# Copies in VectorE's softmax chains written as reductions of a one-element axis, and ScalarE's second square roots placed between roundings

**Profiler page.** The page is one execution under the profiler, slowest core; times in us unless marked ns, Lnnn a source line. Parts: engine busy times, 40 slices in busy tenths (PEclk is TensorE's granted clock), DMA queues, the critical chain, the costliest instruction groups (busy, mean ns, idle before and its releaser), DMA issues.

```text
span 1934.0 us, 31568 instructions
## 1 busy us (share of the span) xinstructions
PE 1830.8 (95%) x11740; PEld 1675.5 (87%) x11740; DVE 1455.1 (75%) x2404; ACT 855.9 (44%) x1312; POOL 832.3 (43%) x462
## 2 busy tenths in 40 slices
PE   7999999999999999998899999999999999998977
PEld 6898998989898989897798989898989899897755
DVE  2268778787878787877679787878787887877456
ACT  3435454444445454445344444544454545443332
POOL 3326354353535353536434353535353635435452
PEclk9999999999999999999899999999999999999988
DMA  4611001010101010102221010101010010102410
GB/s 155 222 44 29 36 21 42 0 64 0 64 0 64 0 64 0 53 1 92 98 82 64 0 64 0 64 0 64 0 60 3 21 42 21 44 1 82 159 50 19
DMA packets 21816, 91.26 MB, mean 47 GB/s; under 512 B 2947, under 2 KB 2947, under 8 KB 19213
## 3 DMA queue, kind: packets, MB, share of 16 engines
q1 hardware_dynamic: 21773, 90.67, 13.5%
HBM read 82.40 MB, written 8.26 MB: 47 GB/s over the span
## 4 chain that ended last, share of the span: by engine, by line
PE 81%; DVE 8%; issue 5%; DMA 2%; ACT 2%; POOL 1%; SPq 0%; DVEq 0%; ACTq 0%
PE banks L1052 23%; PE banks L1053 23%; PE banks L1054 23%; PE banks L1142 8%; PE banks L1144 4%; DVE p_sb L869 3%; DMA stage<-wq 1%; DVE v_lo L806 1%; POOL cx_lo L431 1%; DVE p_sb L877 0%; POOL wv_lo L431 0%; DVE turned L887 0%; DVE mx L814 0%; DMA stage<-wv 0%; ACT v_hi L591 0%
## 5 line engine op out<-in xcount | busy, mean ns | idle before, releaser
L469 POOL TENSOR_TENSOR pt<-p_sb,pt 125x896 fp32r<-125x896 f32 x192 | 419.3, 2184 | 337.0 <-ACT pt L616 337.0
L1052 PE MATMUL banks<-wv_hi,cx_hi 128*125 128x256 f32 x1536 | 432.0, 281 | 2.1 <-DVE v_lo L806 2.1
L1053 PE MATMUL banks<-wv_lo,cx_hi 128*125 128x256 f32 x1536 | 430.7, 280 | 0.0
L1054 PE MATMUL banks<-wv_hi,cx_lo 128*125 128x256 f32 x1536 | 430.1, 280 | 0.0
L1052 PE MATMUL banks<-cx_hi,wk_hi 128*128 128x500 f32 (+1 forms) x832 | 327.3, 393 | 8.8 <-ACT w_sb L605 4.8
L1053 PE MATMUL banks<-cx_lo,wk_hi 128*128 128x500 f32 (+1 forms) x832 | 325.1, 391 | 0.0
L1054 PE MATMUL banks<-cx_hi,wk_lo 128*128 128x500 f32 (+1 forms) x832 | 325.0, 391 | 0.0
L431 POOL TENSOR_TENSOR cx_lo<-stage,cx_hi 128x1000 fp32r<-128x1000 f32 (+2 forms) x105 | 266.2, 2565 | 56.8 <-ACT cx_hi L545 47.5
L1052 PEld LDWEIGHTS banks<-wv_hi,cx_hi 128*125 128x125 f32 x1536 | 285.0, 186 | 4.5 <-DVE v_lo L806 2.7
L475 POOL TENSOR_TENSOR w_sb<-w_sb 128x224 f32<-128x224 f32 x64 | 42.6, 666 | 568.2 <-ACT w_sb L605 568.2
L1053 PEld LDWEIGHTS banks<-wv_lo,cx_hi 128*125 128x125 f32 x1536 | 284.7, 185 | 1.3
(11 more groups left out here) (146 smaller groups left out, 3580.0 us busy)
## 6 DMA issues: line engine op xcount, KB each, us to landing
stage<-ctx SPq DMA_DIRECT2D x96, 500.0 KB, 4.4
stage<-wq SPq DMA_DIRECT2D x8, 1024.0 KB
stage<-wo SPq DMA_DIRECT2D x8, 1024.0 KB
q_dram<-qo SPq DMA_DIRECT2D x4, 896.0 KB, 8.0
o_dram<-qo SPq DMA_DIRECT2D x4, 896.0 KB, 3.5
qo<-q_dram SPq DMA_DIRECT2D x4, 896.0 KB, 4.7
qo<-o_dram SPq DMA_DIRECT2D x4, 896.0 KB, 5.8
stage<-wk SPq DMA_DIRECT2D x2, 1024.0 KB
```

Source lines behind the costliest of these rows:

```text
L469: nc.gpsimd.tensor_tensor(third_of(pt_lo, j), third(j), third_of(pt_hi, j).bitcast(F32), ALU.subtract).then_inc(p_lo_done, 1)
L1052: nc.tensor.matmul(dst, ah, bh, start=first, stop=False)
L1053: nc.tensor.matmul(dst, ah, bl, start=False, stop=False)
L1054: return nc.tensor.matmul(dst, al, bh, start=False, stop=last)
```

**Old kernel.**

| what | value |
|---|---|
| median of 3 runs | 1934.25 us (1932.22 to 1939.58) |
| the profiled execution: time, span | 1935.74 us, 1934.0 us |
| TensorE busy | 1830.8 us (95%) |
| VectorE busy | 1455.1 us (75%) |
| ScalarE, GpSimd busy | 855.9 us (44%), 832.3 us (43%) |
| mean granted TensorE clock | 0.973 |
| TensorE idle until a value subtraction of L806 | 57.0 us in 28 waits |
| chain that ended last | PE 81%, DVE 8% (L869 alone 3%), issue 5% |

**Computes.**

```python
x = x + tanh(g_xattn[0]) * xattn(layernorm(x), ctx, wq, wk, wv, wo)
x = x + tanh(g_ffn[0]) * ffn(layernorm(x), w1q, a1, b1, w3q, a3, b3, w2q, a2, b2)

def xattn(query, value, wq, wk, wv, wo):      # query (8, 56, 512), value (8, 1500, 512)
    q = (query @ wq).reshape(b, tq, 32, 128)
    k = (value @ wk).reshape(b, tk, 8, 128)   # each K/V head serves 4 query heads
    v = (value @ wv).reshape(b, tk, 8, 128)
    scores = einsum('bqhd,bkhd->bhqk', q / sqrt(128), repeat(k, 4))
    probs = softmax(scores, axis=-1)
    return einsum('bhqk,bkhd->bqhd', probs, repeat(v, 4)).reshape(b, tq, 4096) @ wo
```

**Patch.** Four places on VectorE change their instruction from a copy to a reduction, by maximum or by sum, over an added last axis of one element: the gather of the maxima, the spread of the maxima, the gather of the sums and the spread of the inverted sums. On ScalarE, the four square roots of the second layer norm no longer stand together behind the rounding of `b1_rows`: two stand ahead of it, one behind it, and one behind the rounding of `b3_rows`.

```diff
--- before.py
+++ after.py
@@ -549,12 +549,13 @@
                 act.wait_ge(use_full, n + 1)
                 nc.scalar.activation(dst, src, copy).then_inc(use_hi, 1)
 
-            def layernorm_std(i):
-                for t in range(NT):
-                    act.wait_ge(var_ready, i * NT + t + 1)
-                    nc.scalar.activation(std[0:TT, t:t + 1], std[0:TT, t:t + 1], ACT.Sqrt).then_inc(std_ready, 1)
-
-            layernorm_std(0)
+            def layernorm_std(i, t):
+
+                act.wait_ge(var_ready, i * NT + t + 1)
+                nc.scalar.activation(std[0:TT, t:t + 1], std[0:TT, t:t + 1], ACT.Sqrt).then_inc(std_ready, 1)
+
+            for t in range(NT):
+                layernorm_std(0, t)
             hi_part(L_WQ[0], W4, wq_hi[0])
             for f in range(NF):
                 take(f, xT[:, 0, f, :], banks[:, LN_BANKS[f], 0:TOK])
@@ -690,9 +691,12 @@
                 split_out(k)
             hi_part(L_FFN, HID, w1h)
             hi_part(L_FFN + 1, HID, w3h)
+            layernorm_std(1, 0)
+            layernorm_std(1, 1)
             hi_part(L_FFN + 2, HID, b1_rows, rows=LAST3 + 4)
-            layernorm_std(1)
+            layernorm_std(1, 2)
             hi_part(L_FFN + 3, HID, b3_rows, rows=LAST3 + 4)
+            layernorm_std(1, 3)
             hi_part(L_FFN + 4, 2 * len(HCH), a2h[:, 0:2 * len(HCH)])
 
             act.wait_ge(y_full, NT)
@@ -823,7 +827,8 @@
                                         ALU.max).then_inc(max_step, 1)
                 dve.wait_ge(max_step, s * CHAIN + 5)
                 for q in range(QUADS):
-                    ins = nc.vector.tensor_copy(all_mx[0:32, q * RB:(q + 1) * RB], quad_mx[q * 32:(q + 1) * 32, :])
+                    ins = nc.vector.tensor_reduce(all_mx[0:32, q * RB:(q + 1) * RB],
+                                                  quad_mx[q * 32:(q + 1) * 32, :].unsqueeze(2), AX.X, ALU.max)
                 ins.then_inc(max_step, 1)
                 dve.wait_ge(max_step, s * CHAIN + 6)
                 for q in range(QUADS):
@@ -832,7 +837,8 @@
                                             ALU.max).then_inc(max_step, 1)
                 dve.wait_ge(max_step, s * CHAIN + 10)
                 spread = turned[:, 0:R].rearrange("p (b n) -> p b n", b=RB)
-                nc.vector.tensor_copy(spread, row_mx[:, :].unsqueeze(2).to_broadcast([128, RB, 32])).then_inc(max_step, 1)
+                wide = row_mx[:, :].unsqueeze(2).unsqueeze(3).to_broadcast([128, RB, 32, 1])
+                nc.vector.tensor_reduce(spread, wide, AX.X, ALU.max).then_inc(max_step, 1)
                 dve.wait_ge(max_step, s * CHAIN + 11)
                 nc.vector.transpose(shift, turned[:, 0:R]).then_inc(shift_ready, 1)
 
@@ -866,8 +872,8 @@
 
                 dve.wait_ge(sum_step, n * SUM_CHAIN + (rows + 2))
                 for q in range(QUADS):
-                    ins = nc.vector.tensor_copy(all_rs[0:32, q * 2 * RB:(q + 1) * 2 * RB],
-                                                quad_rs[q * 32:(q + 1) * 32, :])
+                    ins = nc.vector.tensor_reduce(all_rs[0:32, q * 2 * RB:(q + 1) * 2 * RB],
+                                                  quad_rs[q * 32:(q + 1) * 32, :].unsqueeze(2), AX.X, ALU.add)
                 ins.then_inc(sum_step, 1)
 
             def sums_rows(n, rows=2):
@@ -884,8 +890,9 @@
                 dve.wait_ge(sum_step, n * SUM_CHAIN + (rows + 4))
                 nc.vector.reciprocal(row_rs[:, :], row_rs[:, :]).then_inc(sum_step, 1)
                 dve.wait_ge(sum_step, n * SUM_CHAIN + (rows + 5))
-                nc.vector.tensor_copy(turned[:, :].rearrange("p (b n) -> p b n", n=32),
-                                      row_rs[:, :].unsqueeze(2).to_broadcast([128, 2 * RB, 32])).then_inc(sum_step, 1)
+                wide = row_rs[:, :].unsqueeze(2).unsqueeze(3).to_broadcast([128, 2 * RB, 32, 1])
+                nc.vector.tensor_reduce(turned[:, :].rearrange("p (b n) -> p b n", n=32), wide, AX.X,
+                                        ALU.add).then_inc(sum_step, 1)
 
             def sums_spread(n, rows=2):
```

**Forecast.** The prediction took TensorE to bound the kernel, with gaps in the attention loop where it waits for VectorE's value roundings. A gain of 75 + 8 + 3.5 - 4 = 82 us gave 1852 us, range 1841 to 1868 us.

**Outcome.** Run time went down by 4.4%.

The changed kernel takes 1849.12 us as the median of 4 runs (1847.33 to 1849.88), beside 1933.24 us (1926.48 to 1939.58) for 4 runs of the kernel before. The ratio is 0.956, with a 95% interval of 0.953 to 0.960. In the profile PE is TensorE and PEld its weight loads, DVE is VectorE, ACT ScalarE, POOL GpSimd, and a line ends with how often the instruction ran.

What follows compares the result with a forecast made beforehand.

Steps and rivals of the forecast that it cites:

- The cause: Attention loop, sum chain: tiny VectorE copies wait for GpSimd's running instruction, reductions don't and should take about 0.2 us each.
- The loop's 75 us: 14 halves with a context split lose 5.3 us each, by pitches of 54.2 and 48.9 us; gain 75 us.
- The strongest way to the other side: Reductions with nothing to reduce wait for GpSimd as copies do; only 3.5 us remain, 1931 us; chance 0.04 for within 0.5%.
- The 8 us of the switch and the last batch: Switch of groups and last batch: one stall each, estimated at 4 us each, together 8 us gained.
- The 3.5 us of the second layer norm: First square root stands behind ACT's load wait and 1.35 us rounding, its variance ready earlier; gain about 3.5 us.
- The 4 us of added cost: Wider spreads as reductions cost VectorE 2 us, output products falling under GpSimd's splits 2 us more.

**Why the prediction was right in sum, and which of its terms were not.**

The forecast was 1852 us (1841 to 1868 us) and the kernel took 1849.12 us. The main cause is that small copies on VectorE had to wait for GpSimd's subtractions of the next context, and as reductions of a one-element axis they don't. Four copies of 14 elements on 32 partitions took 8.61 us where they take 0.66 us now; the 28 halves of the loop, 14 of them with a split of the next context by GpSimd, fell from 1443.4 to 1366.0 us, 77 of the 86 us between the two traces. With GpSimd's subtractions cut to 8 columns of 1000 and every copy left as it was, the halves took 1367.5 us; with the sum gather alone as reductions, 1377.4 us.

**The cause: right, but the length of the wait is not one instruction.** The forecast said that copies wait for GpSimd's running instruction. In the 14 halves they waited longer: the first copy stood for 6.0 us, through the rest of one subtraction and two more, until GpSimd paused. At the switch of groups it was as forecast: the four copies took 0.96, 2.30, 2.23 and 2.24 us, one subtraction each, without a pause of GpSimd. The Trainium skill, page "SBUF — State Buffer", section "Who interferes with whom", says that VectorE and GpSimd share one pair of ports as an exclusive lock, that copies in a 2-port mode and instructions with two SBUF inputs contend for it (the latter with a GpSimd instruction that reads SBUF), and that on trn2 a reduction never does. The traces agree: none of the 132 reductions of the gather took more than 0.16 us, four of them 0.66 us under GpSimd's work where the copies took 8.61 us, and the product of two SBUF operands ahead of the last maxima took 6.91 us instead of 0.38 us.

**The loop's 75 us: right, 77 us measured.** The term came from the distance in time (the pitch) of the same step in successive halves with equal TensorE work, 54.2 us with a split and 48.9 us without, and not from the idle time alone. That mattered: in the kernel before TensorE waited 57.0 us in all for the value subtractions, 44.8 us of it in these halves, and the other 32 us of the 77 us came from matmuls that took longer, mostly at a lower granted clock (0.64 on average over the 4.7 us behind one such wait, 0.98 over the whole loop, where it is 1.00 now). The pitch holds both.

**The strongest way to the other side: fallen.** Reductions with nothing to reduce do not run as the copies do; 0.66 us against 8.61 us for four shows it.

**The 8 us of the switch and the last batch: mis-sized, 0.6 us measured.** They were taken to be two more losses of the same kind. At the switch of groups the gain was 1.5 us: TensorE waited there for 4.7, 4.8 and 1.9 us before and waits for 8.5 and 2.9 us after, so the idle time moved to the next wait. The chain of waits of the kernel after shows what that is, an output product, a store, a load and the weight split behind it, one after the other (start, us, what):

```profile
874.81 1.42 DVE qo L906
876.25 5.84 DMA o_dram<-qo
...
882.52 6.68 DMA stage<-wv
889.23 1.92 ACT wv_hi L545
...
891.21 4.54 POOL wv_lo L431
```

From the start of the product to the end of the split this chain takes 20.9 us, where it took 18.0 us before, with a product of 0.38 us and a store of 3.76 us. No run tried the switch by itself.

The last batch with the output projection took 0.9 us longer, 160.1 us. Before, its wait was in the spread of the inverted sums:

```profile
1746.89 8.60 DVE L887 COPY turned<-p_sb 128x448 f32<-128x448 f32 x1
```

With that gone, the output product right behind it reaches GpSimd's subtraction of output weights and waits 6.91 us, and TensorE stands 8.2 us for the last subtractions of the maxima instead of 5.4 us for the value subtractions. With these GpSimd subtractions held back until the product was made, the product took 0.38 us and this stretch 154.5 us, 5.6 us less.

**The 3.5 us of the second layer norm: mis-sized, 8.2 us measured**, all of it by the square roots' place: from the first variance to the end it took 81.8 us before and 73.6 us after, and with that change alone, in one run, the same 73.6 us. The term held only the wait behind the rounding. The timeline of ACT and DVE, of the kernel before and then of the kernel after, shows two terms more:

```profile
1855.68 1.28 ACT L555 ACT_TABLE_LOAD   x1
1856.97 0.20 ACT L555 ACTIVATE std<-std 112x1 f32<-112x1 f32 x1
...
1857.41 1.69 DVE L775 TENSOR_SCALAR qo<-p_sb,mv,rstd 112x512 f32<-112x512 f32 x1
```

```profile
1770.75 1.28 ACT L555 ACT_TABLE_LOAD   x1
1774.52 0.20 ACT L555 ACTIVATE std<-std 112x1 f32<-112x1 f32 x1 [2.49 <-DVE std L765]
...
1774.96 0.55 DVE L779 TENSOR_SCALAR qo<-p_sb,mv,rstd 112x512 f32<-112x512 f32 x1
```

The table load of 1.28 us now runs while ScalarE waits for the variance, and the first normalisation no longer falls under a GpSimd subtraction (1.69 to 0.55 us). From the first variance to the first normalised tile it was 6.9 us and is 1.0 us; the other 2.3 us come behind it, in the transposes and the feed-forward block, and were not taken apart.

**The 4 us of added cost: not there in the loop.** The wider spread takes 0.62 us instead of 0.39 us, and the output product in the halves falls into a pause of GpSimd (0.43 us); TensorE is idle for none of the loop's 1366 us. The output products did fall under GpSimd's subtractions elsewhere, at the switch (1.42 us instead of 0.38 us) and in the last batch (6.91 us), where the forecast had put a gain of 8 us. The misses, +4.7 us in the layer norm, +4 us of cost that did not come and -7.4 us at the switch and the end, nearly cancel; with the loop's 2 us more they leave 4 us. That the sum came so close is luck in these three terms; the loop's term is not.

**What stays open.** What lets a copy in between two GpSimd subtractions is not known. With all parts of the change but the sum gather the kernel took 1881.36 us, so the gather's copies cost 32 us there, 28 of them in the loop, and not 77 us: GpSimd made one more pause of 0.1 us, in which the first copy ended after 3.37 us, and the four took 6.04 us instead of 8.61 us. With the square roots alone changed, so with every copy as before, the first copy got in after 1.35 us in two of the 14 halves, without such a pause, and these two halves lost about 2 us each as well. Of the four places that became reductions, the spread of the maxima shows no gain of its own: it takes 0.39 us either way.

**What to carry to other kernels.**

A VectorE instruction that is far longer than its elements explain, only while GpSimd works, is likely waiting for it: compare the same line in a quiet stretch and a reduction in the same stretch, and price the wait by the pitch of two equal stretches, since the pitch holds the slower clock behind the gap as well as the gap. Writing a small copy as a reduction of a one-element axis takes the wait away, but the next instruction of the waiting kind then meets the same GpSimd work: look down the order of the engine for copies and for products of two SBUF operands, and move GpSimd's long instructions behind them where they are in no hurry. Put a ScalarE function that needs its table ahead of work that waits for a load, so that the table is loaded in the wait.

**What the runs showed of the hardware.**

VectorE's copies of 32x14 elements took 0.16 us alone and up to 6.0 us under GpSimd's subtractions, and none of the 132 reductions of the same shape took more than 0.16 us. A copy did not always get in at the end of the running subtraction: in the 14 halves the first one stood through the rest of one subtraction and two more of 2.3 us each, while at the switch of groups each of four copies got in behind one. Four copies in 8.61 us cost a half about 5.5 us, four in 6.04 us only 2.0 us. A TensorE gap of 2.95 us was followed by a granted clock of 0.64 over 4.7 us, while gaps of 0.2 to 0.5 us, three to a half, left it at 1.00 with all parts of the change but the sum gather.
